# An attention and expert layer on one core: norm variances and shifts on GpSimd, scatters in halves, late picks on VectorE, new orders of work

## The chip, the core and the metric

The kernel runs on one core of a Trainium2 chip. Its engines work side by side, each through its own list of instructions in order, and wait for one another by semaphores: TensorE (PE in the profile, its weight loads PEld), VectorE (DVE), ScalarE (ACT), GpSimd (POOL) and SyncE (SP), which here only issues loads and stores. The metric is the time of one execution on the device in microseconds (us). The kernel before takes 452.13 us, the median of three runs (451.61 to 452.96).

## The reference

8192 tokens of width 128 come as 128 sequences of 64. Each token is normalised, attends (causally, inside its sequence) to a context that serves as keys and values, and the result is added to it. The sum is normalised again and goes through a layer of experts: a router picks two of eight for each token, and one shared expert works on all of them.

```python
x = x + xattn(layernorm(x), ctx, ctx)        # softmax(q k^T / sqrt(128), causal) v, 64 x 64 per sequence
h = layernorm(x)
logits = h @ gate_w.T                        # 8 experts
idx = top_k(logits + beta, 2); c = sigmoid(logits[idx])
x = x + sum_k c_k * down[idx_k](silu(gate[idx_k] h) * (up[idx_k] h))   # width 128 -> 256 -> 128
      + shared_down(silu(shared_gate h) * (shared_up h))
```

All of it is in float32.

## The kernel before, in words

**Stages.** In the first stage, some 205 us, the tokens go through in 16 groups of 512 (`G`); a group is four tiles of 128 tokens (`GT`). What a group needs runs over all engines, and the engines are several groups apart from each other. In the second stage the tokens lie in DRAM, sorted by their pair of experts, and 78 steps each work on a tile of 128 of them with that pair's weights. The change doesn't edit the second stage, but for one semaphore.

**A group's way through the first stage.** `load_x`, `load_c` fetch it (SyncE). `statistics(g, 0)` on VectorE takes mean and variance of each row. The variance plus epsilon (`variances`, L902, VectorE) is raised to -1/2 (`powers`, L441, GpSimd), and the mean times that is the shift (`shifts`, L907, VectorE). Two of the four tiles are normalised on GpSimd (`normalise_x`, L448; the first four groups on VectorE, `normalise_first`, L890), which needs no shift, and two on ScalarE (`shift_x`, L668), which does. TensorE transposes the tiles (`transpose_xn`, L1433), ScalarE copies them back, TensorE takes the scores (`mask_scores`, `score`, L1448), VectorE their row maximum (`row_max`, L915), ScalarE the exponentials, TensorE transposes these and applies them to the context (`attend`, L1473), and VectorE adds the result to `x` (`residual`, L930). `statistics(g, 1)` on that sum leads to the second norm: its variance and shift are made in one instruction with those of the first norm three groups ahead (`LEAD`), so `variances(j)`, `powers(j)`, `shifts(j)` serve the first norm of group j and the second one of group j - 3. ScalarE normalises (`normalise`, L659), TensorE transposes and routes (`transpose_xn2`, L1485, `route`, L1493, `turn_logits`, L1499), VectorE chooses two experts (`bias_logits`, `choose`), GpSimd multiplies the choice by the tanh of the logits (`pick`, L465), VectorE sums that to the two weights (`weights`, L983). TensorE numbers the tokens within each pair's list (`ranks`, L1514), VectorE makes row numbers of it (`slots`, L988), and GpSimd scatters the four tiles' rows to their places in DRAM by four indirect DMAs (`scatter`, L478). Beside that the shared expert works on the same rows (`shared_gate_mm`, `shared_up_mm`, `hidden`, `shared_down_mm`, `sum_up`).

**What sets the order.** Every engine's list is written out by hand: single calls for the first groups, a loop over two groups at a time, single calls again for the last. Nothing is reordered while it runs. Buffers set further bounds: `x` has five (`RX`), so the load of group g waits for the residual of group g - 5 (`load_x`); `c` has four; the sorted rows' staging has seven.

**End of the first stage.** After the last ranks TensorE reads out how long each list is (`list_ends`, L1555), VectorE makes the table of tiles (`tile_table`), TensorE spreads it (`spread_table`), VectorE writes it out as numbers (`slot_tables`), and SyncE loads tiles from the rows it names, once all scatters have landed.

## Time and profile before

| | |
|---|---|
| median of three runs | 452.13 us |
| the profiled execution | 451.35 us, of which its span 449.6 |
| PE, busy in the span | 395.8 us (88%) |
| DVE | 295.7 us (66%) |
| ACT | 236.7 us (53%) |
| POOL | 251.6 us (56%) |
| granted TensorE clock, mean | 0.978 |
| chain that ended last | PE 53%, issue 3%, DVE 3%, another core or an unknown queue 2% |

The span runs from the first instruction to the last; the rest of the execution's time lies around it. The granted clock is a share of 2.4 GHz. Most of TensorE's time in the chain lies in the second stage (gate and up products of the tiles, L1609, 30%; down products, L1633, 16%).

### The profile page before, as it was taken

The numbers are of one execution on the slowest core, as the hardware profiler recorded it, in microseconds if no ns is written. First come the engines' busy times: TensorE is split into PE (matmuls) and PEld (weight loads), VectorE is DVE, ScalarE is ACT, GpSimd is POOL, SyncE is SP. The second block draws the span as 40 slices with busy tenths as digits, with TensorE's granted clock in tenths as the row PEclk, the third lists the DMA queues.
The fourth block names the chain that finished last, engine by engine and source line by source line (L and its number), as shares of the span: only waits on it lengthen the run. The fifth ranks groups of instructions, "written<-read, shape, count | busy, mean of one in ns | idle before, by whom it ended". The sixth has DMA issues, their size and how long they took to land.

```text
span 449.6 us, 11090 instructions
## 1 busy us (share of the span) xinstructions
PE 395.8 (88%) x3321; PEld 325.6 (72%) x3321; DVE 295.7 (66%) x1308; ACT 236.7 (53%) x558; POOL 251.6 (56%) x275
## 2 busy tenths in 40 slices
PE   8868788979797868889687979999999999999994
PEld 3435555546473544558677869999999999999993
DVE  4986777676867758666365537666667776666663
ACT  3686666666666755423433546555422246655650
POOL 6636666575666565643687887555540004555564
PEclk9999998989989999999799999999999999999998
DMA  7953434666231211124655786333433212332232
GB/s 244 321 171 96 120 119 140 199 202 212 75 139 55 70 48 50 61 65 116 117 94 82 80 96 90 54 48 50 55 44 70 67 33 29 51 49 32 19 31 24
DMA packets 43049, 41.78 MB, mean 93 GB/s; under 512 B 5688, under 2 KB 31808, under 8 KB 42992
## 3 DMA queue, kind: packets, MB, share of 16 engines
q1 hardware_dynamic: 30864, 30.69, 23.9%
q0 software_dynamic: 12128, 10.40, 17.0%
q8 instruction: 28, 0.46, 0.4%
q14 instruction: 29, 0.24, 0.2%
HBM read 24.17 MB, written 16.90 MB: 91 GB/s over the span
## 4 chain that ended last, share of the span: by engine, by line
PE 53%; issue 3%; DVE 3%; another core or an unknown queue 2%; POOL 1%; ACT 1%; POOLq 0%; DVEq 0%; ACTq 0%
PE gu_pair L1609 30%; PE bank L1633 16%; PE bank L1575 2%; PE bank L1548 2%; DVE t_hid L1171 1%; PE bank L1536 1%; PE bank L1527 1%; POOL out L529 1%; ACT rows L659 0%; PE gu_pair L1822 0%; PE gu_pair L1493 0%; POOL sorted_rows L478 0%; POOL rstd L441 0%; DVE x L930 0%
## 5 line engine op out<-in xcount | busy, mean ns | idle before, releaser
L529 POOL DMA_INDIRECT out<-t_out,tile_in x64 | 100.2, 1566 | 104.2 <-DVE t_out L1211 96.1
L1609 PE MATMUL gu_pair<-tile_T,W_slot 128*128 128x128 f32 x1024 | 127.2, 278 | 1.0 <-ACT tile_T L727 0.5
L1609 PEld LDWEIGHTS gu_pair<-tile_T,W_slot 128*128 128x128 f32 x1024 | 121.4, 194 | 1.6 <-issue 1.5
L756 ACT ACTIVATE t_silu<-gu_pair 128x512 f32<-128x512 f32 (+1 forms) x78 | 46.4, 594 | 121.6 <-PE gu_pair L1609 109.0
L1171 DVE SCALAR_TENSOR_TENSOR t_hid<-t_silu,gu_pair 128x512 f32<-128x512 f32 (+1 forms) x78 | 53.2, 683 | 63.5 <-PE gu_pair L1609 29.0
L1633 PE MATMUL bank<-W_down,t_hid 128*128 (+1 forms) x620 | 84.3, 279 | 11.8 <-DVE t_hid L1171 9.8
L1633 PEld LDWEIGHTS bank<-W_down,t_hid 128*128 128x128 f32 x620 | 76.5, 194 | 14.4 <-issue 14.4
L478 POOL DMA_INDIRECT sorted_rows<-rows,slot x64 | 63.5, 993 | 21.4 <-issue 18.4
L746 ACT ACTIVATE W_slot<-W 128x512 f32 x128 | 73.1, 622 | 3.4 <-DVE slot_pair L1062 2.0
L441 POOL TENSOR_TENSOR rstd<-var_eps,minus_half 128x8 f32<-128x8 f32 (+1 forms) x19 | 27.9, 1467 | 39.5 <-DVE var_eps L902 39.5
L1548 PE MATMUL bank<-shared_dn,hid 128*128 128x128 f32 x256 | 35.9, 295 | 3.7 <-issue 2.3
L1548 PEld LDWEIGHTS bank<-shared_dn,hid 128*128 128x128 f32 x256 | 33.3, 208 | 7.3 <-issue 6.3
L489 POOL DMA_INDIRECT left_in<-sorted_rows,left_index x27 | 26.1, 968 | 17.2 <-DVE left_index L1089 9.3
L1536 PE MATMUL bank<-xn_T,shared_gu 128*128 128x512 f32 x64 | 35.2, 632 | 0.6 <-ACT silu_g L723 0.6
L1527 PE MATMUL bank<-xn_T,shared_gu 128*128 128x512 f32 x64 | 33.0, 603 | 0.0
L930 DVE SCALAR_TENSOR_TENSOR x<-gu_pair,inv_sum,x_sb 128x128 f32<-128x128 f32 x64 | 18.0, 344 | 18.8 <-remote 13.5
L659 ACT ACTIVATE rows<-x,shift,rstd 128x128 f32<-128x128 f32 x64 | 26.3, 485 | 4.5 <-DVE shift L907 4.3
L1609 PE MATMUL gu_pair<-tile_T,W 128*128 128x128 f32 x216 | 26.4, 275 | 0.0
L1609 PEld LDWEIGHTS gu_pair<-tile_T,W 128*128 128x128 f32 x216 | 25.2, 192 | 0.0
L1211 DVE SCALAR_TENSOR_TENSOR t_out<-bank,t_weight,t_part 128x128 f32<-128x128 f32 x64 | 22.5, 351 | 2.3
L1002 DVE TENSOR_TENSOR hid<-silu_g,bank 128x512 f32<-128x512 f32 x32 | 21.6, 677 | 3.1 <-issue 2.7
L1121 DVE COPY tile_T<-bank 128x128 f32<-128x128 f32 (+1 forms) x76 | 23.3, 307 | 0.0
(158 smaller groups left out, 550.3 us busy)
## 6 DMA issues: line engine op xcount, KB each, us to landing
tile_in<-sorted_rows SPq DMA_DIRECT2D x91, 66.5 KB
x_sb<-x SPq DMA_DIRECT2D x16, 256.0 KB, 4.3
c_T<-ctx_cols SPq DMA_DIRECT2D x16, 256.0 KB
c_sb<-ctx SPq DMA_DIRECT2D x16, 256.0 KB, 3.9
out<-acc SPq DMA_DIRECT2D x16, 256.0 KB
sorted_rows<-padding SPq DMA_DIRECT2D x1, 2128.0 KB, 13.0
sorted_rows<-left_in SPq DMA_DIRECT2D x27, 66.5 KB
sorted_rows<-rows,slot POOLq DMA_INDIRECT x64
```

Of the source, the lines that this page charges most:

```text
L441: e.tensor_tensor(rstd[:, j % 2, n], var_eps[:, n], minus_half[:, n], ALU.pow).then_inc(s_rstd, 1)
L478: e.indirect_dma_start(sorted_rows, bass.IndirectOffsetOnAxis(ap=slot[:, g % RR, i:i + 1], axis=0), rows[:, g % RR, i, :], None).then_inc( ...
L529: e.indirect_dma_start(out_flat, bass.IndirectOffsetOnAxis(ap=tile_in[:, tiles_of(i)[0] % NR, ID:ID + 1].bitcast(I32), axis=0), t_out[:, q ...
L659: r = e.activation(rows[:, g % RR, i, 0:D], x2[:, g % RG, i], ACT.Identity, bias=shift[:, (g + LEAD) % 2, 1, i:i + 1], scale=rstd[:, (g + ...
L746: r = e.activation(W_slot[:, q % TX, h], W[:, bass.ds(experts[q][h] * WN, WN)], ACT.Copy)
L756: e.activation(t_silu[:, 0:n * M], gate_up_pair[i % 2][0][:, 0:n * M], ACT.Silu).then_inc(s_t_silu, 1)
L1171: e.scalar_tensor_tensor(out=t_hid[:, i % 2, 0:n * M], in0=t_silu[:, 0:n * M], scalar=0.5, in1=gate_up_pair[i % 2][1][:, 0:n * M], op0=ALU ...
L1527: e.matmul((G0, G1)[m], shared_gu[:, 0, m * P:(m + 1) * P], xn2_T[:, g % RT], start=True, stop=True).then_inc(s_gate[m], 1)
L1536: e.matmul((U0, G0)[m], shared_gu[:, 1, m * P:(m + 1) * P], xn2_T[:, g % RT], start=True, stop=True).then_inc(s_up[m], 1)
L1548: r = e.matmul(Y[:, i * D:(i + 1) * D], hid[:, g % 2, m, i * P:(i + 1) * P], shared_dn[:, m], start=(m == 0), stop=(m == MC - 1), skip_gro ...
L1609: r = e.matmul(bank[:, c:c + P], w, tile_T[:, i % TX, tile], start=True, stop=True, skip_group_check=True)
L1633: r = e.matmul(y, t_hid[:, i % 2, c:c + P], w, start=(m == 0), stop=(m == MC - 1), skip_group_check=True)
```

## The change

`x` gets seven buffers and its loads are issued two groups further ahead, the first ones in another order. `variances` and `shifts` move from VectorE to GpSimd: there the negative mean is kept beside the variance, and the shift is its product with the power. From group 4 on GpSimd normalises one tile in place of two and ScalarE three. `scatter` takes a half, two DMAs a call, and other work stands between halves. For the last three groups the pick is made on VectorE (`pick_late`). The three loads of the experts' weights share one semaphore. The lists of all engines are written anew; shown are the loops of GpSimd, VectorE and TensorE (ScalarE's is changed in the same manner) and GpSimd's end.

```diff
-        RX, RC, RR, RG, RT = 5, 4, 7, 4, 4
+        RX, RC, RR, RG, RT = 7, 4, 7, 4, 4
...
+        minus_mean = sb("minus_mean", [P, 2, GT])
...
             load_x(0)
-            load_c(0)
             load_x(1)
             e.dma_start(router[:], gate_w).then_inc(s_router_in, 16)
+            load_c(0)
+            load_x(2)
             load_c(1)
-            load_x(2)
+            load_x(3)
...
-                if it + 3 < G:
-                    load_x(it + 3)
+                if it + 5 < G:
+                    load_x(it + 5)
...
+            def variances(j):
+                n = norms(j)
+                if j < G:
+                    e.wait_ge(s_moments[0], j + 1)
+                if j >= LEAD:
+                    e.wait_ge(s_moments[1], j - LEAD + 1)
+                if j:
+                    e.wait_ge(s_shift, j)
+                    e.wait_ge(s_rstd, j)
+                e.tensor_scalar(minus_mean[:, n], moments[:, j % 2, n, :, 0], -1.0, None, ALU.mult).then_inc(s_var_eps, 1)
+                e.tensor_scalar(var_eps[:, n], moments[:, j % 2, n, :, 1], EPS, None, ALU.add).then_inc(s_var_eps, 1)
...
+            def shifts(j):
+                n = norms(j)
+                e.wait_ge(s_rstd, j + 1)
+                e.tensor_tensor(shift[:, j % 2, n], minus_mean[:, n], rstd[:, j % 2, n], ALU.mult).then_inc(s_shift, 1)
...
-                for i in range(GT // 2):
-                    r = e.tensor_scalar(xn[:, i], x_sb[:, g % RX, i], moments[:, g % 2, 0, i, 0:1],
-                                        rstd[:, g % 2, 0, i:i + 1], ALU.subtract, ALU.mult)
-                r.then_inc(s_normal[0], 1)
+                e.tensor_scalar(xn[:, 0], x_sb[:, g % RX, 0], moments[:, g % 2, 0, 0, 0:1],
+                                rstd[:, g % 2, 0, 0:1], ALU.subtract, ALU.mult).then_inc(s_normal[0], 1)
...
-                for i in range(GT):
+                for i in range(half * GT // 2, (half + 1) * GT // 2):
                     e.indirect_dma_start(
...
-                for i in range(GT // 2, GT):
+                for i in range(GT // 2 if g < FIRST else 1, GT):
                     r = e.activation(xn[:, i], x_sb[:, g % RX, i], ACT.Identity,
...
+            def pick_late(g):
+
+                e.wait_ge(s_is_chosen, g + 1)
+                e.wait_ge(s_tanh, g + 1)
+                e.wait_ge(s_weights, g)
+                e.tensor_tensor(picked[:, :, :, 0:E], is_chosen[:, :, :, :],
```

The loops, two groups a turn, in the order in which the engine works (for VectorE and TensorE several calls to a line):

```diff
 GpSimd
-            for g in range(1, 7, 2):
-                token_numbers(g + 5)
-                powers(g + 5)
-                normalise_x(g + 5)
-                pick(g + 1)
-                scatter(g)
-                token_numbers(g + 6)
-                powers(g + 6)
-                normalise_x(g + 6)
-                scatter(g + 1)
-                pick(g + 2)
+            for g in range(2, 6, 2):
+                scatter(g, 1)
+                pick(g + 1)
+                normalise_x(g + 5)
+                scatter(g + 1, 0)
+                token_numbers(g + 3)
+                variances(g + 6)
+                powers(g + 6)
+                shifts(g + 6)
+                token_numbers(g + 4)
+                pick(g + 2)
+                scatter(g + 1, 1)
+                normalise_x(g + 6)
+                scatter(g + 2, 0)
+                variances(g + 7)
+                powers(g + 7)
+                shifts(g + 7)
 VectorE
-            for g in range(1, 7, 2): statistics(g+3,1) statistics(g+6,0) variances(g+6) bias_logits(g+2) choose(g+2)
-                shifts(g+6) hidden(g+1,0) slots(g+2) inverse_sums(g+4) hidden(g+1,1) sum_up(g) residual(g+4)
-                statistics(g+4,1) row_max(g+5) statistics(g+7,0) variances(g+7) bias_logits(g+3) choose(g+3)
-                weights(g+2) shifts(g+7) inverse_sums(g+5) sum_up(g+1) slots(g+3) hidden(g+2,1) weights(g+3)
-                hidden(g+2,0) row_max(g+6) residual(g+5)
+            for g in range(2, 6, 2): slots(g+2) inverse_sums(g+4) sum_up(g) row_max(g+5) residual(g+4)
+                statistics(g+4,1) bias_logits(g+3) choose(g+3) sum_up(g+1) hidden(g+2,0) slots(g+3) hidden(g+2,1)
+                statistics(g+8,0) inverse_sums(g+5) weights(g+3) residual(g+5) statistics(g+5,1) row_max(g+6)
+                statistics(g+9,0) bias_logits(g+4) choose(g+4) hidden(g+3,0) weights(g+4) hidden(g+3,1)
 TensorE
-            for g in range(1, 7, 2): mask_scores(g+4) score(g+4) attend(g+3) transpose_xn2(g+2) shared_gate_mm(g+1,0)
-                route(g+2) shared_up_mm(g+1,0) transpose_probs(g+4) turn_logits(g+2) shared_down_mm(g)
-                transpose_xn(g+5) shared_up_mm(g+1,1) ranks(g+2) mask_scores(g+5) shared_gate_mm(g+2,1) attend(g+4)
-                transpose_xn2(g+3) shared_gate_mm(g+2,0) score(g+5) route(g+3) shared_down_mm(g+1) turn_logits(g+3)
-                shared_up_mm(g+2,1) shared_gate_mm(g+3,1) transpose_xn(g+6) transpose_probs(g+5) ranks(g+3)
-                shared_up_mm(g+2,0)
+            for g in range(2, 6, 2): route(g+2) shared_up_mm(g+1,0) shared_up_mm(g+1,1) turn_logits(g+2)
+                shared_down_mm(g) shared_gate_mm(g+2,1) transpose_xn(g+5) transpose_probs(g+4) ranks(g+2)
+                transpose_xn2(g+3) mask_scores(g+5) score(g+5) attend(g+4) route(g+3) shared_gate_mm(g+2,0)
+                turn_logits(g+3) shared_down_mm(g+1) shared_up_mm(g+2,0) transpose_probs(g+5) transpose_xn(g+6)
+                ranks(g+3) shared_up_mm(g+2,1) shared_gate_mm(g+3,1) mask_scores(g+6) attend(g+5)
+                transpose_xn2(g+4) shared_gate_mm(g+3,0) score(g+6)
 GpSimd, the end
-            powers(18)
-            scatter(13)
-            pick(14)
-            scatter(14)
-            pick(15)
-            scatter(15)
+            variances(18)
+            powers(18)
+            shifts(18)
+            scatter(13, 1)
+            scatter(14, 0)
+            scatter(14, 1)
+            scatter(15, 0)
+            scatter(15, 1)
```

After the last ranks TensorE had two matrix products and a down-projection ahead of `list_ends`; now one product is.

## Rows read from the trace of the kernel before

**Rows 1.** Busy us by stretch: PE, PEld, DVE, ACT, POOL; granted clock, DMA share, GB/s.
```profile
281.00:441.00 160.00, 160.00 (x1437) 160.00 (x1436) 104.68 (x335) 79.22 (x142) 67.07 (x44) 1.00 0.32 45
60.23:83.77 23.54, 20.16 (x165) 12.76 (x164) 17.20 (x97) 15.49 (x44) 15.37 (x19) 0.93 0.49 159
0.00:34.39 34.39, 28.49 (x231) 14.62 (x232) 25.30 (x165) 21.70 (x69) 18.75 (x61) 1.00 0.77 241
```

**Rows 2.** VectorE in order of time, residuals: start, us, instruction, [idle before, releaser].
```profile
40.66 1.13 DVE L930 SCALAR_TENSOR_TENSOR x<-gu_pair,inv_sum,x_sb 128x128 f32<-128x128 f32 x4 [1.78 <-remote]
...
83.77 1.12 DVE L930 SCALAR_TENSOR_TENSOR x<-gu_pair,inv_sum,x_sb 128x128 f32<-128x128 f32 x4 [0.71 <-PE gu_pair L1473]
...
176.52 1.13 DVE L930 SCALAR_TENSOR_TENSOR x<-gu_pair,inv_sum,x_sb 128x128 f32<-128x128 f32 x4 [1.51 <-remote]
```

**Rows 3.** What VectorE waited for, 34.39 to 176.52: us, times, longest.
```profile
DVE x L930 <- remote: 13.5, 7, 2.5
DVE neg_max L915 <- remote: 8.8, 6, 2.4
DVE list_next L988 <- PE gu_pair L1514: 5.6, 5, 2.0
DVE x L930 <- PE gu_pair L1473: 5.1, 6, 1.9
DVE neg_max L915 <- PE gu_pair L1448: 2.2, 2, 1.3
```

**Rows 4.** TensorE in order of time, an attend in the loop.
```profile
81.99 0.67 PE L1473 MATMUL gu_pair<-c_sb,probs_T 64*64 64x128 f32 x16
```

**Rows 5.** GpSimd in order of time, scatters: the first, and two of a later group.
```profile
34.86 1.24 POOL L478 DMA_INDIRECT sorted_rows<-rows,slot  x1 [0.70 <-issue]
...
81.75 1.09 POOL L478 DMA_INDIRECT sorted_rows<-rows,slot  x1 [0.18 <-issue]
83.14 0.97 POOL L478 DMA_INDIRECT sorted_rows<-rows,slot  x1 [0.30 <-issue]
```

**Rows 6.** TensorE and VectorE in order of time, the attention of group 0.
```profile
12.88 0.67 PE L1473 MATMUL gu_pair<-c_sb,probs_T 64*64 64x128 f32 x16
...
13.65 1.13 DVE L930 SCALAR_TENSOR_TENSOR x<-gu_pair,inv_sum,x_sb 128x128 f32<-128x128 f32 x4
```

**Rows 7.** VectorE in order of time, two waits of the start.
```profile
6.35 0.16 DVE L907 SCALAR_TENSOR_TENSOR shift<-moments,rstd 128x4 f32<-128x4 f32 x1 [1.24 <-POOL rstd L441]
...
26.84 0.87 DVE L873 BATCH_NORM_STATS2 stats<-x_sb 128x6 f32<-128x128 f32 x4 [1.55 <-DMA x_sb<-x]
```

**Rows 8.** Groups by line: busy us, mean ns of one, idle before, releasers.
```profile
L907 DVE SCALAR_TENSOR_TENSOR shift<-moments,rstd 128x8 f32<-128x8 f32 (+1 forms) x19 | 3.0, 159 | 3.3 <-POOL rstd L441 3.2
...
L448 POOL TENSOR_SCALAR xn<-x_sb,moments,rstd 128x128 f32<-128x128 f32 x24 | 19.0, 794 | 5.7 <-PE gu_pair L1433 5.3
L465 POOL TENSOR_TENSOR picked<-is_chosen,tanh_l 128x64 f32<-128x64 f32 x16 | 5.2, 326 | 3.3 <-DVE is_chosen L965 2.5 <-DVE rows L983 0.5
...
L553 POOL MEMSET minus_half<- 128x8 f32 x1 | 0.1, 105 | 0.1
...
L668 ACT ACTIVATE xn<-x_sb,shift,rstd 128x128 f32<-128x128 f32 x32 | 13.9, 482 | 5.4 <-DVE shift L907 5.4
```

**Rows 9.** In order of time, the end: weights of group 15, last scatter, `list_ends`.
```profile
192.85 0.23 DVE L983 TENSOR_REDUCE rows<-picked 128x8 f32<-128x72 f32 x1 [1.48 <-POOL picked L465]
...
193.85 1.00 POOL L478 DMA_INDIRECT sorted_rows<-rows,slot  x1 [1.03 <-issue]
...
193.43 0.30 PE L1555 MATMUL gu_pair<-list_next,last_row 128*128 128x28 f32 x2
```

**Rows 10.** Chain of waits where the tiles begin: start, us, what.
```profile
212.25 5.71 another core or an unknown queue
```

**Rows 11.** Busy us of each engine and granted clock, a stretch right after.
```profile
218.11:224.94 6.83, 6.07 (x28) 6.07 (x29) 3.82 (x12) 3.27 (x6) 4.17 (x4) 0.50 0.51 97
```

More of the change, by code:

```diff
@@ new lines, in gpsimd_program @@
+            powers(4)
+            shifts(4)
+            normalise_x(4)
+            pick(0)
+            scatter(0, 0)
+            variances(5)
+            powers(5)
+            shifts(5)
+            pick(1)
+            scatter(0, 1)
+            scatter(1, 0)
+            variances(6)
+            powers(6)
+            shifts(6)
+            normalise_x(5)
+            scatter(1, 1)
+            pick(2)
+            normalise_x(6)
+            scatter(2, 0)
+            variances(7)
+            powers(7)
@@ new lines, in vector_program @@
+            statistics(8, 0)
+            bias_logits(3)
+            inverse_sums(5)
+            choose(3)
+            sum_up(1)
+            hidden(2, 1)
+            slots(3)
+            hidden(2, 0)
+            weights(3)
+            row_max(6)
+            residual(5)
+            statistics(5, 1)
+            hidden(3, 0)
+            bias_logits(4)
+            choose(4)
+            statistics(9, 0)
+            hidden(3, 1)
+            weights(4)
+            for g in range(2, 6, 2):
@@ L1311, in vector_program @@
+                hidden(g + 3, 0)
+                weights(g + 4)
+                hidden(g + 3, 1)
+            slots(8)
+            inverse_sums(10)
+            sum_up(6)
+            row_max(11)
+            residual(10)
             statistics(10, 1)
-            statistics(13, 0)
-            variances(13)
+            statistics(14, 0)
             bias_logits(9)
+            sum_up(7)
             choose(9)
-            shifts(13)
-            hidden(8, 0)
-            slots(9)
             inverse_sums(11)
@@ L1347, in vector_program @@
[L1347 to L1349 removed]
+            residual(13)
+            statistics(13, 1)
+            row_max(14)
+            bias_logits(12)
             weights(11)
[L1351 to L1357 removed]
             choose(12)
             hidden(11, 0)
+            slots(12)
+            hidden(11, 1)
@@ L1700, in tensor_program @@
+            attend(4)
+            route(3)
+            shared_gate_mm(2, 0)
+            shared_up_mm(2, 0)
+            transpose_xn(6)
+            turn_logits(3)
+            shared_down_mm(1)
+            transpose_probs(5)
+            shared_up_mm(2, 1)
+            mask_scores(6)
+            shared_gate_mm(3, 1)
+            ranks(3)
+            transpose_xn2(4)
+            score(6)
+            attend(5)
+            shared_gate_mm(3, 0)
+            for g in range(2, 6, 2):
                 route(g + 2)
```

541 lines of the change are left out of this document (286 added, 255 removed).

## The prediction

> **What bounds the kernel now.** I read the stages first, then who waits for whom, then two stretches in order of time. From 281 to 441 us (the tiles) TensorE is busy for all of its 160.00 us [rows 1]; the change leaves that stage alone. So a gain or a loss arises in the first 205 us, while rows are normalised, attended, routed and scattered. There no engine is full: in one turn of the loop (two groups, 60.23 to 83.77, 23.54 us) TensorE is busy 20.16, VectorE 17.20, ScalarE 15.49, GpSimd 15.37 [rows 1]. From the residual of group 3 (40.66) to that of group 15 (176.52) it is 135.86 / 12 = 11.32 us a group [rows 2].
>
> What makes a turn longer than any engine's work is in the waits. Between 34.39 and 176.52 VectorE's residual waited 13.5 + 5.1 us for `attend`, its row maximum 8.8 + 2.2 for `score`: 29.6 us in 21 waits, against 5.6 for the ranks [rows 3]. "Remote" there means that the semaphore rose long after the recorded end of the matmuls. In time order: an `attend` is recorded from 81.99 for 0.67 us [rows 4], and its reader starts at 83.77, after 0.71 us of idle [rows 2], 1.1 us behind that end. GpSimd's scatter DMAs of a group stand exactly there: the first from 81.75 to 82.84, the second from 83.14, then one each 1.27 us (0.97 and a gap of 0.30), four in all [rows 5]. Before there is any scatter (the first starts at 34.86 [rows 5]) the same matmuls, from 12.88 for 0.67 us, let their reader go at 13.65, 0.1 us after their end [rows 6]. So I read: results that fall into a run of scatters come late, by about 0.7 us of waiting when one DMA stands before them, by up to 2.5 [rows 3] when several do. TensorE works in order, so what follows is late too.
>
> The Trainium skill (SBUF — State Buffer, Who interferes with whom) states that a DMA never contends with a compute engine. By that rule the late results would have a cause other than the scatters, cutting a scatter in two would move nothing on TensorE, and the sum would end where the second rival does. The contrast of rows 5 and 6 speaks against it here, yet one trace doesn't exclude a coincidence of place in the loop.
>
> **The change, part by part.** Times are against the profiled execution: span 449.60, 1.75 more around it, 451.35 in all; the median of the runs shown is 0.78 above that.
>
> *Start.* `x` in seven buffers: VectorE's statistics at 26.84 waited 1.55 us for the `x` of group 5, whose load waits for a buffer to come free [rows 7]. With seven it is fetched at the start: -1.55 (bounds -1.55, and 0 if something else is late there). The price is on SP's queue: one `x` (256 KB) more stands ahead of `c` of group 0, at 241 GB/s [rows 1] some 1.1 us. With it `c` ends 1 MB down the queue, 4.4 us at that rate, while the `attend` of group 0 runs at 12.88 [rows 6]; between lie the statistics, the norm and the transposes, which hide it; bare it would be +1.1. The padding of the scattered rows falls 512 KB (2.2 us) behind, under the time to the first scatter at 34.86 [rows 5].
>
> *Variances and shifts to GpSimd.* Removed from VectorE: 19 variances and 19 shifts, 159 ns each by the shifts' row [rows 8], which take their engine about 0.09 because neighbours overlap. Early on VectorE also stood 1.24 us for the power at 6.35 [rows 7], and about as long for the next one; statistics of groups 1 and 2 now stand there. On GpSimd each norm gains three short operations. The trace has none of this shape there; the nearest are a 128x8 memset at 105 ns and a 128x64 product at 326 ns [rows 8]; I take 0.15 each, nearer to the first, whose size it is. Two of them lengthen the chain to the first attention, +0.3; the rest comes off a VectorE that is nearly full until 34 us (25.30 busy of 34.39, the first microseconds empty [rows 1]): ten instructions by 0.09 are 0.9. Net -0.6 (bounds +0.65, if the two cost 0.326 and the relief is worth nothing; -3.4, if both early waits count). Queued behind GpSimd's new wait for the moments stand the power, the shift and the next scatter; the power waited for the same moments before, through the variance, so there is no new place of waiting. In the loop the 0.18 a group off VectorE counts only where VectorE itself is late; I take half: -0.1 a group, 12 groups, -1.2 (0 to -2.4).
>
> *Three norm tiles on ScalarE.* Twelve groups by one more tile of 482 ns, and one of 794 ns less on GpSimd [rows 8]. ScalarE is idle for 8.05 us of a turn [rows 1]. 0 (bounds 0 and +5.8, all twelve exposed). Per turn GpSimd gives 2 x 0.79 and takes 6 x 0.15: still about 15.
>
> *Scatters by halves, with the new orders.* Same 64 DMAs. A half puts at most two DMAs (2.5 us) ahead of a late result. Of the 21 waits 8 were named (5.1 and 2.2 us, mean 0.91) and 13 remote (22.3, mean 1.72) [rows 3]. If each long one became a short one, 13 x 0.81 = 10.5 us go. But two halves a group are twice as many places to be caught, and the gaps are short: in the loop a pick (0.33) and one tile (0.79) lie between [rows 8]. Bounds -10.5 and, with one short wait more a group, 12 x 0.91 = +10.9. I take a third of the gain, -3.5: the new orders will bring `attend` and `score` clear of a half sometimes, not always, and the run behind which a result is released is shorter wherever it falls. The edits of order without a price of their own (hidden products, ranks, down-projections moved by a place or two) go in here: what they win or lose is a wait of the same list.
>
> *Late picks on VectorE and the end.* VectorE's weights of group 15 waited 1.48 us for GpSimd's pick, which stood behind a scatter; the last scatter starts at 193.85 after 1.03 us idle [rows 9]. On VectorE the pick (0.33 at most, GpSimd's own [rows 8]) waits for the tanh instead, and behind it stand the weights, the slots and the shared experts' products; I allow 0.5 for that. `list_ends`, recorded at 193.43 [rows 9], moves ahead of one down-projection and one gate product, so the table that opens the tiles comes earlier, but TensorE must still finish the same shared matmuls before its first tile. Gain 1.48 + 1.03 for the two waits, less 0.5 and 0.33, rounded to -1.5 (0, if the shared matmuls end last anyway; -4, if the table's path and both waits all count). The merged semaphore for the experts' weights waits for loads that are issued beside groups 7 to 9 and first used at 205: 0.
>
> Sum: -1.55 - 0.6 - 1.2 + 0 - 3.5 - 1.5 = -8.35; 451.35 - 8.35 = 443.0, and with the 0.78 a median of 443.8. Late next are the ranks (5.6 us in 5 waits [rows 3]) and TensorE itself.
>
> **Rivals.**
> *Slower: more places to be caught.* Each group has two runs of scatters in place of one, and each catches `attend` or `score` for a short 0.91 us, in TensorE's in-order queue: +10.9, against -1.55 - 0.6 - 1.2 - 1.5 = -4.85, gives 457.4, median 458.2. It decides from 4.85 / 12 = 0.40 us more a group. For it: the gap between halves (0.33 + 0.79) is no longer than the lateness. Against: number and time of the DMAs are the same.
> *The lateness isn't the scatters'.* Halves give nothing, the rest remains: 446.5, median 447.3. For it: a turn repeats one order, so a late matmul meets the same neighbours each time. Against: rows 6.
> *All long waits shorten.* -10.5 in place of -3.5: 436.0, median 436.8. For it: VectorE's 6.34 us of idle a turn [rows 1]. Against: ranks and TensorE's 20.16 are close behind.
> *No change: the gain is lost where the tiles begin.* There the chain of waits holds 5.71 us put down to nothing that is profiled [rows 10], and right behind that idle time TensorE ran 6.83 us at the lower of its two levels, 1.2 GHz, granted 0.50 [rows 11]. What hangs there are results beside gathers and loads whose times count from the end of this stage; a second such hang costs 5.71 + 6.83 / 2 = 9.1: 443.0 + 9.1 = 452.1, median 452.9. For it: nothing in the change protects that place. Against: the gathers start from the same events in the same order.
>
> **How the numbers follow.** Forecast 0.43, with its own range 438 to 450; slower 0.20; not the scatters' 0.17; all long waits 0.11; no change 0.09. The range goes down past the third rival to 434, as the bounds of the start and the end add up to some 5 us more than taken, and up to 457, which leaves out about half of the slower case. A run of this kernel can tell about 0.3% (1.4 us) from no change. Faster: 0.43 + 0.17 + 0.11 = 0.71, less 0.01 for the forecast's own upper tail: 0.70; within 0.3%: 0.09 + 0.01 = 0.10; slower: 0.20.
>
> **What would show it.** Start: no wait for `x` near 27 us, the first scatter some 2 us earlier. Loop: under 11 us a group from residual 3 to residual 15, waits for `attend` and `score` under 27 us, none over 2. If their number rises above 21 and their sum above 30, the slower rival holds; if the sum stays and the group is shorter, it was the orders. End: no wait for a pick, the last scatter within 0.4 us of the one before it. Tiles: one hang of 5 to 6 us, as now. The prediction is wrong if a group takes 11.3 us or more, or if ScalarE's third tile or GpSimd's short operations (over 0.33 us each) are what others wait for.

## Result: the kernel after, and its profile

The changed kernel takes 431.97 us (430.22 to 435.23, 10 runs), the kernel before 452.63 on the same chip: a ratio of 0.9563, 95% interval 0.9530 to 0.9596. That is 4.4% faster and below the range that was forecast. In the profiled execution the span went from 449.60 to 432.1 us, by 17.5, where the sum had 8.35.

The residuals of the changed kernel, VectorE in order of time (columns as in [rows 2]):

```profile
36.50 1.13 DVE L1025 SCALAR_TENSOR_TENSOR x<-gu_pair,inv_sum,x_sb 128x128 f32<-128x128 f32 x4 [0.16 <-PE gu_pair L1574]
...
117.38 1.13 DVE L1025 SCALAR_TENSOR_TENSOR x<-gu_pair,inv_sum,x_sb 128x128 f32<-128x128 f32 x4 [2.47 <-remote]
...
157.16 1.12 DVE L1025 SCALAR_TENSOR_TENSOR x<-gu_pair,inv_sum,x_sb 128x128 f32<-128x128 f32 x4 [0.32 <-PE gu_pair L1574]
```

| stretch (us) | before | after | difference | forecast |
|---|---|---|---|---|
| start to the residual of group 3 | 40.66 | 36.50 | -4.16 | -2.15 |
| that to the residual of group 15 ("the loop" below) | 135.86 | 120.66 | -15.20 | -4.7 |
| that to the first gather of the tiles | 31.40 | 32.53 | +1.1 | -1.5 |
| first gather to the end of the span | 241.7 | 242.4 | +0.7 | 0 |

The gain is the loop's, and it is three times the forecast. What VectorE waited for between 36.5 and 157.16, which answers to [rows 3]:

```profile
DVE neg_max L1010 <- remote: 5.0, 4, 2.1
DVE x L1025 <- remote: 5.0, 2, 2.5
DVE neg_max L1010 <- PE gu_pair L1549: 3.9, 4, 1.2
DVE x L1025 <- PE gu_pair L1574: 1.4, 3, 0.8
DVE list_next L1092 <- PE gu_pair L1615: 1.3, 5, 0.4
```

The waits for `attend` and `score` fell from 29.6 us in 21 [rows 3] to 15.3 in 13. Two of those left are of over 2 us for `attend` (the longest 2.50) and two for `score`, where the prediction had none over 2. Busy time of the engines in the loop, for before and after (columns as in [rows 1]), and before in the three stretches of it with a granted clock of 0.50:

```profile
40.66:176.52 135.86, 112.91 (x950) 72.18 (x951) 98.30 (x550) 89.25 (x256) 87.19 (x103) 0.96 0.39 123
74.75:78.16 3.41, 3.41 (x12) 2.26 (x12) 2.83 (x27) 2.88 (x8) 1.78 (x3) 0.50 0.98 340
98.64:102.06 3.42, 3.42 (x15) 2.61 (x14) 2.95 (x27) 2.67 (x6) 1.67 (x1) 0.50 1.04 350
122.54:125.95 3.41, 3.41 (x16) 3.03 (x16) 3.20 (x27) 3.01 (x6) 1.78 (x2) 0.50 0.73 265
```

```profile
36.50:157.16 120.66, 110.75 (x981) 71.80 (x981) 96.83 (x529) 94.59 (x272) 90.41 (x132) 0.99 0.44 136
```

Before, TensorE stood idle for 22.95 us of the loop, after for 9.91. Each of the three slow stretches comes behind an idle time. Here is the first: ScalarE, then TensorE, of the kernel before, in order of time:

```profile
73.46 0.60 ACT L702 ACTIVATE xn_T<-gu_pair 128x512 f32<-128x512 f32 x1 [2.52 <-remote]
74.11 0.43 PE L1493 MATMUL gu_pair<-xn_T,router_T 128*32 128x128 f32 x8 [2.07 <-issue]
```

ScalarE's copy of TensorE's transposes waits 2.52 us, and the `route` that reads the copy finds TensorE idle for 2.07 us (2.10 and 2.08 ahead of the other two stretches).

After the change the long waits that are left fall where GpSimd still issues several scatters almost in one run. Here is the one ahead of 117.38, first TensorE, then GpSimd, in order of time:

```profile
113.50 0.67 PE L1574 MATMUL gu_pair<-c_sb,probs_T 64*64 64x128 f32 x16
```

```profile
111.66 1.09 POOL L495 DMA_INDIRECT sorted_rows<-rows,slot  x1 [0.20 <-issue]
113.05 0.97 POOL L495 DMA_INDIRECT sorted_rows<-rows,slot  x1 [0.30 <-issue]
114.04 0.34 POOL L481 TENSOR_TENSOR picked<-is_chosen,tanh_l 128x64 f32<-128x64 f32 x1
114.54 0.99 POOL L495 DMA_INDIRECT sorted_rows<-rows,slot  x1 [0.16 <-issue]
115.84 0.97 POOL L495 DMA_INDIRECT sorted_rows<-rows,slot  x1 [0.30 <-issue]
```

The `attend` is recorded up to 114.17. Its reader starts at 117.38, 0.57 us after the last of the four DMAs (116.81).

### The profile page after: what moved, and what is told of

It reads as the page before. It is cut to its first block, busy times and chain, and to the rows that moved or that the text cites. A ratio compares the mean times of both kernels' runs of the same rounds, so it can differ in the third digit from the quotient of the medians.

```text
span 432.1 us, 11130 instructions
## 1 busy us (share of the span) xinstructions
PE 392.9 (91%) x3325; PEld 325.5 (75%) x3325; DVE 292.4 (68%) x1273; ACT 240.3 (56%) x570; POOL 255.6 (59%) x317
## 4 chain that ended last, share of the span: by engine, by line
PE 65%; POOL 9%; issue 8%; DVE 8%; another core or an unknown queue 4%; ACT 3%; POOLq 1%; DVEq 0%; ACTq 0%
PE gu_pair L1710 30%; PE bank L1734 16%; PE bank L1649 3%; POOL rstd L455 3%; POOL sorted_rows L495 3%; PE bank L1628 3%; PE bank L1637 2%; PE bank L1676 2%; PE bank L1526 2%; ACT rows L734 2%; PE gu_pair L1586 2%; DVE t_hid L1275 1%; PE gu_pair L1549 1%; DVE x L1025 1%
## 5 line engine op out<-in xcount | busy, mean ns | idle before, releaser
L1710 PE MATMUL gu_pair<-tile_T,W_slot 128*128 128x128 f32 x1024 | 129.0, 279 | 1.8 <-issue 1.0
L495 POOL DMA_INDIRECT sorted_rows<-rows,slot x64 | 64.6, 1009 | 22.0 <-issue 20.3
L1649 PEld LDWEIGHTS bank<-shared_dn,hid 128*128 128x128 f32 x256 | 32.0, 203 | 3.8 <-issue 3.8
L1649 PE MATMUL bank<-shared_dn,hid 128*128 128x128 f32 x256 | 33.9, 289 | 1.0 <-DVE hid L1106 0.9
L1637 PE MATMUL bank<-xn_T,shared_gu 128*128 128x512 f32 x64 | 33.5, 617 | 1.4 <-ACT silu_g L798 1.4
L1628 PE MATMUL bank<-xn_T,shared_gu 128*128 128x512 f32 x64 | 33.5, 610 | 0.0
```

The lines of the kernel that those rows point to most:

```text
L495: e.indirect_dma_start(sorted_rows, bass.IndirectOffsetOnAxis(ap=slot[:, g % RR, i:i + 1], axis=0), rows[:, g % RR, i, :], None).then_inc( ...
L1628: e.matmul((G0, G1)[m], shared_gu[:, 0, m * P:(m + 1) * P], xn2_T[:, g % RT], start=True, stop=True).then_inc(s_gate[m], 1)
L1637: e.matmul((U0, G0)[m], shared_gu[:, 1, m * P:(m + 1) * P], xn2_T[:, g % RT], start=True, stop=True).then_inc(s_up[m], 1)
L1649: r = e.matmul(Y[:, i * D:(i + 1) * D], hid[:, g % 2, m, i * P:(i + 1) * P], shared_dn[:, m], start=(m == 0), stop=(m == MC - 1), skip_gro ...
L1710: r = e.matmul(bank[:, c:c + P], w, tile_T[:, i % TX, tile], start=True, stop=True, skip_group_check=True)
```

## Experiments

"Loop" is the stretch from the residual of group 3 to that of group 15, "end" that from there to the first gather, both in the profiled execution; ratios are to the kernel before, timed on the same chip in the same series. The kernel before took 452.6 to 459.4 us in these series. Kernels without a ratio were run once. The series ran on several chips, so ratios are compared by their intervals; loops and starts are of one execution each. In "single DMAs" with the picks on VectorE and the old orders, the first two of a group's four scatters stand in a row again, as the pick between them is gone.

| kernel | residual 3 | loop | end | ratio (95%) |
|---|---|---|---|---|
| before | 40.66 | 135.86 | 31.40 | 1 |
| changed | 36.50 | 120.66 | 32.53 | 0.956 (0.953-0.960) |
| changed, whole scatters | 37.63 | 141.86 | 32.65 | 0.999 (0.995-1.003) |
| before, halves | 38.22 | 118.16 | 39.86 | 0.963 (0.960-0.966) |
| before, fills for scatters | 37.15 | 103.74 | | |
| changed, fills for scatters | 36.51 | 105.86 | | |
| before, plain DMAs, GpSimd | 38.78 | 103.78 | | |
| before, plain DMAs, spread | 37.36 | 103.77 | | |
| before, plain DMAs, SyncE | 39.25 | 103.73 | | |
| before, halves, late picks | 39.03 | 119.58 | 34.82 | 0.960 (0.950-0.969) |
| changed, norms on VectorE | 37.91 | 123.43 | 31.07 | 0.957 (0.949-0.966) |
| changed, `x` in five buffers | 41.23 | 131.40 | 29.81 | 0.976 (0.967-0.986) |
| changed, two norm tiles back | 36.59 | 125.17 | 30.83 | 0.966 (0.959-0.972) |
| before, single DMAs | 38.30 | 124.00 | 36.98 | 0.970 (0.961-0.979) |
| the same, picks on VectorE | 39.20 | 115.91 | 35.05 | 0.953 (0.948-0.959) |
| before, halves, picks on VectorE | 38.23 | 119.14 | 39.37 | 0.965 (0.957-0.972) |
| changed, steady list | 36.31 | 124.90 | 29.89 | 0.958 (0.952-0.965) |
| the same, picks on VectorE | 36.98 | 126.86 | 30.26 | 0.966 (0.958-0.974) |
| the same, single DMAs | 38.27 | 135.89 | 34.91 | 0.998 (0.994-1.002) |
| before, single DMAs, picks on VectorE, seven `x` | 36.99 | 113.97 | 35.82 | 0.955 (0.949-0.961) |

### Halves without the rest, the rest without halves

The changed kernel with a whole group's scatters in one run:

```diff
             def scatter(g, half):
+                if half:
+                    return
...
-                for i in range(half * GT // 2, (half + 1) * GT // 2):
+                for i in range(GT):
```

> The changed kernel with all four scatter DMAs of a group issued in one run, at the place of the first half; orders, variances on GpSimd, norm tiles and x buffers as changed. Theory A (TensorE's results are held back while scatter DMAs fly, the longer the more of them go in one run): the stretch from the residual of group 3 to that of group 15, 120.66 us in the changed kernel and 135.86 before, comes back to 128 to 138 us, with waits of over 2 us for attend or score in most groups; the whole 438 to 450. Theory B (the new orders, the shorter work on VectorE and the x buffers made the gain, not the length of the runs): the stretch stays at 119 to 124 us and the whole at 429 to 435. Theory C (the lateness has nothing to do with scatters): as B.

The loop was 141.86, beyond even theory A's range, and the ratio 0.9991: without the halves the change shows no gain, and its loop is 6.0 us worse than before. The other way round, before with GpSimd's list alone changed, to halves that stand apart:

```diff
-                powers(g + 5)
-                normalise_x(g + 5)
-                pick(g + 1)
-                scatter(g)
+                powers(g + 5)
+                scatter(g - 1, 1)
+                normalise_x(g + 5)
+                pick(g + 1)
+                scatter(g, 0)
```

> The kernel before with nothing changed but GpSimd's list: each group's scatters cut into two halves with a power or a normalisation between them, wherever the list has one. Theory A (length of the run of scatters): the stretch from the residual of group 3 to that of group 15 falls from 135.86 to 121 to 130 us, the long waits for score and attend from 29.6 to 10 to 18 us, the whole to 436 to 447. Theory B (orders and work moved off VectorE): 133 to 138 us, the whole 449 to 456. Theory C (lateness not the scatters'): as B.

The loop was 118.16, below theory A's range and 2.5 us shorter than the changed kernel's own; the ratio was 0.9632. VectorE's waits and the busy times of this loop:

```profile
DVE rows L996 <- POOL picked L465: 5.1, 4, 2.1
DVE x L943 <- remote: 3.4, 2, 2.3
...
DVE x L943 <- PE gu_pair L1486: 2.4, 5, 1.2
```

```profile
38.22:156.38 118.16, 107.15 (x954) 67.79 (x951) 97.86 (x549) 89.92 (x258) 86.84 (x100) 1.00 0.45 141
```

The 13.5 + 5.1 us for `attend` of [rows 3] are 5.8 here, and the row maximum waits 0.3 us once. TensorE's idle time fell from 22.95 to 11.01, its busy time from 112.91 to 107.15; the granted clock is 1.00 throughout. The three stretches at 0.50 last 10.24 us, in which TensorE was busy throughout; if it did half the work in them, they explain 5.1 of those 5.76. The end grew by 8.5. A cut also moves half of the scatters to another place in the list; no run here changes the length of a run without its place.

### Is it the scatters?

Before and changed, each with a fill (a write of a constant over an unused tile) of 1 us in the place of every scatter, and all scatters behind the loop. The sorted rows need 16 buffers for that; the kernel before, below, had seven:

```diff
-        RX, RC, RR, RG, RT = 5, 4, 7, 4, 4
+        RX, RC, RR, RG, RT = 5, 4, 16, 4, 4
...
-                    e.indirect_dma_start(
-                        sorted_rows, bass.IndirectOffsetOnAxis(ap=slot[:, g % RR, i:i + 1], axis=0),
-                        rows[:, g % RR, i, :], None).then_inc(s_scattered[g % RR], 16)
...
+                    e.memset(idle[:], 0.0).then_inc(s_idled, 1)
```

> The kernel before with a 1-us fill of an unused tile by GpSimd in the place of each scatter DMA of the loop, and all 64 scatters issued one after the other behind the loop (rows, slots and numbers kept in 16 buffers); the result is whole, the end is longer by some 40 to 60 us, and only the loop is read. Theory A: VectorE's waits for score and attend between 34 and 177 us fall from 29.6 to under 6 us, none over 1.2, and the stretch from the residual of group 3 to that of 15 from 135.86 to 105 to 118 us, about 9 to 9.8 us a group. Theory B or C (the lateness comes from other transfers or from TensorE itself): the stretch stays within 4 us of 135.86.

> The changed kernel with the same exchange: fills of 1 us in the loop, all 64 scatters behind it; only the loop is read. Theory A: the stretch from the residual of group 3 to that of 15 falls from 120.66 to 106 to 116 us, no wait for attend or score over 1.2 us, and the difference to the kernel before with the same exchange is under 5 us of the 15.2: nearly all that the change gained there was lateness of TensorE's results behind scatters. Theory B (orders and moved work): this one keeps 10 us or more of its lead on the kernel before with the same exchange. Theory C: the stretch stays within 4 us of 120.66.

The loops were 103.74 and 105.86: theory A, and more of it than the range had. The buffers don't explain it: in the loop of the kernel before no wait for a free one is listed; ScalarE, which fills them, waits there only for shifts, 1.7 us in all. ScalarE's waits for TensorE that are marked remote, 28.7 us in 12 before, are none with fills, like VectorE's. The scatters cost the loop 32.1 us before and 14.8 after, and without them the changed kernel's loop is 2.1 us the slower. In the kernel before with fills, TensorE is busy nearly all the time:

```profile
37.15:140.89 103.74, 103.13 (x954) 67.89 (x951) 96.85 (x550) 89.23 (x257) 85.53 (x102) 1.00 0.41 131
```

### What in a scatter?

Three kernels move the same 128 rows of 532 bytes in the loop without lists of addresses (scatters behind the loop again): by GpSimd to consecutive rows, by GpSimd to rows 28 apart, by SyncE to consecutive rows (with fills on GpSimd). The edit of the first:

```diff
-                    e.indirect_dma_start(
-                        sorted_rows, bass.IndirectOffsetOnAxis(ap=slot[:, g % RR, i:i + 1], axis=0),
-                        rows[:, g % RR, i, :], None).then_inc(s_scattered[g % RR], 16)
+                    e.dma_start(sorted_rows[P + STRIDE * N + (g * GT + i) * P:P + STRIDE * N + (g * GT + i + 1) * P, :],
+                                rows[:, g % RR, i, :]).then_inc(s_idled, 16)
```

> The kernel before with each scatter DMA of the loop exchanged for a plain DMA of the same 128 rows of 532 bytes, issued by GpSimd at the same place but to consecutive rows that nothing reads; the 64 scatters themselves come behind the loop, as in the runs with fills, and only the loop is read. Theory A (TensorE's results wait while GpSimd's own DMAs run, indirect or not): the stretch from the residual of group 3 to that of 15 is 125 to 140 us, near the 135.86 with scatters. Theory B (only the indirect DMAs, with their addresses made from a list, do it): 103 to 110, near the 103.74 with fills.

> As the run with plain DMAs from GpSimd in the place of the scatters, but the 128 rows go 28 rows (14.9 KB) apart in memory, as a scatter's rows lie spread; only the loop is read. Theory A (the indirect form holds TensorE's results, not where the rows go): the stretch from the residual of group 3 to that of 15 is 103 to 107 us, as with consecutive rows (103.78). Theory B (the spread of the destinations, by slower writes): 115 to 140 us.

> The kernel before with fills of 1 us on GpSimd in the place of the scatters, all scatters behind the loop, and for each group four plain DMAs of the same 128 rows of 532 bytes issued by SyncE behind the group's store; only the loop is read. Theory A (it is GpSimd's DMAs): the stretch from the residual of group 3 to that of 15 stays at 103 to 108 us. Theory B (it is the traffic of such rows, whoever issues it): 120 to 140 us.

103.78, 103.77 and 103.73 us, with 161, 161 and 160 GB/s in the loop against 131 with fills. Neither the traffic, nor that GpSimd issues it, nor rows that lie apart hold TensorE's results. What is left is the indirect form. A plain DMA also takes GpSimd less time; groups by line, of the first of the three:

```profile
L479 POOL DMA_DIRECT2D sorted_rows<-rows x64 | 35.7, 562 | 5.8 <-DVE slot L1000 3.1 <-DVE rows L988 1.7 <-issue 1.0
```

That is 0.56 us against about 1.0 for a scatter [rows 5]. It isn't what frees the loop: the fills took about as long as scatters (GpSimd was busy for 85.53 us of that loop, 87.19 before) and gave the same 103.74.

The rule weighed in the prediction, the Trainium skill's (SBUF — State Buffer, Who interferes with whom) that a DMA never contends with a compute engine, agrees with these plain DMAs: 103.73 to 103.78 against 103.74 with fills. Read as the prediction read it, as a rule on late results, it doesn't agree with the scatters: 135.86. There the measurement decides.

### The other parts, one by one

Variances and shifts of the changed kernel back on VectorE, here for one norm, first GpSimd's list, then VectorE's:

```diff
-            variances(5)
             powers(5)
-            shifts(5)
...
             statistics(2, 1)
+            variances(5)
             bias_logits(1)
             choose(1)
+            shifts(5)
```

> The changed kernel with variances and shifts back on VectorE, each variance right behind the statistics that complete it, its shift two or three calls later; all else as changed. Theory A (the loop is set by what waits for TensorE's results, VectorE has slack): the stretch from residual 3 to 15 stays at 119 to 123 us and the whole within 2 us of the changed kernel; the start to residual 3 changes by under 1 us. Theory B (VectorE's work is the bound of a group, 0.3 us of it a group come back, and a shift waits for a power of over 1 us): 124 to 130 us, the whole 4 to 10 us longer.

The loop is 2.8 us longer, just past theory A's range, and the residual of group 3 comes 1.4 us later, but the end is shorter and the ratio is 0.9574: no difference that these runs can tell. `x` in five buffers, with the loads of before:

```diff
-        RX, RC, RR, RG, RT = 7, 4, 7, 4, 4
+        RX, RC, RR, RG, RT = 5, 4, 7, 4, 4
-                if it + 5 < G:
-                    load_x(it + 5)
+                if it + 3 < G:
+                    load_x(it + 3)
```

> The changed kernel with x in five buffers and the loads in the order of the kernel before. Theory A (the sum of the prediction): a wait of 1 to 2 us for x near 27 us is back, the residual of group 3 comes 1 to 2 us later, the loop is unchanged at 119 to 123, the whole 1 to 3 us longer. Theory B (seven buffers also uncouple the loads from the residuals inside the loop): the loop takes 124 to 130 us and the whole is 4 to 10 us longer.

Theory B, and a loop beyond its range: 131.40 us, with the residual of group 3 at 41.23, 4.7 us later, since the new order of VectorE asks for `x` four groups ahead and finds it unloaded:

```profile
DVE stats L982 <- DMA x_sb<-x: 12.2, 5, 3.9
```

Two of four normalised tiles on GpSimd again:

```diff
-                e.tensor_scalar(xn[:, 0], x_sb[:, g % RX, 0], moments[:, g % 2, 0, 0, 0:1],
-                                rstd[:, g % 2, 0, 0:1], ALU.subtract, ALU.mult).then_inc(s_normal[0], 1)
+                for i in range(GT // 2):
+                    r = e.tensor_scalar(xn[:, i], x_sb[:, g % RX, i], moments[:, g % 2, 0, i, 0:1],
+                                        rstd[:, g % 2, 0, i:i + 1], ALU.subtract, ALU.mult)
+                r.then_inc(s_normal[0], 1)
```

> The changed kernel with two of the four tiles of a normalised group on GpSimd again (one there and three on ScalarE in the changed kernel) from group 4 on. Theory A (the prediction's 0: neither GpSimd nor ScalarE is the bound): the stretch from residual 3 to 15 at 119 to 123 us, the ratio to the kernel before within 0.952 to 0.962. Theory B (what stands behind scatters in GpSimd's list decides, and 0.8 us more there a group makes shifts, picks and scatters later): 124 to 132 us, ratio 0.963 to 0.985. Theory C (ScalarE has less to do): 115 to 118.5 us.

Theory B: the loop is 4.5 us longer, the ratio 0.9655 (its interval still touches the changed kernel's). In the loop ScalarE's rows wait 9.6 us for GpSimd's shifts, against 3.6 in the changed kernel. Halves on the old orders, with the picks of groups 13 to 15 moved from GpSimd's list to VectorE's:

```diff
-            pick(15)
             scatter(14, 0)
...
+            pick_late(15)
             weights(15)
```

> The kernel before with its scatters cut into halves, as in the run before, and now also the picks of groups 13 to 15 on VectorE, right ahead of their weights. Theory A (the picks queued behind runs of scatters on GpSimd are what made the end of the halves-only kernel long: 39.86 us from the residual of group 15 to the first gather against 32.5 in the changed kernel): that stretch falls to 31 to 35 us, the loop stays at 117 to 121, the ratio to the kernel before comes to 0.943 to 0.957. Theory B (the new orders of the other engines shorten the end): the stretch stays at 37 to 41 us and the ratio at 0.959 to 0.967.

The end fell to 34.82, as A had it, but the ratio 0.9595 (0.950 to 0.969) can't be told from halves alone, and with every pick on VectorE the end was 39.37 again (below). What shortens the end is not settled. With the old orders every kernel with cut scatters has an end of 34.8 to 39.9 us; with the new orders all have 29.8 to 32.7, but for the one with single DMAs (34.9). So against halves alone the rest of the change gains 7.3 us at the end and 1.7 at the start, and loses 2.5 in the loop.

### Shorter runs still

Single DMAs, each followed by other work of GpSimd, and then also every pick on VectorE, in single DMAs and in halves:

```diff
-                scatter(g - 1, 1)
-                normalise_x(g + 5)
+                scatter(g - 1, 2)
+                normalise_x(g + 5, 0)
+                scatter(g - 1, 3)
+                normalise_x(g + 5, 1)
```

> The kernel of the run above with each group's scatters issued one DMA at a time, a power, one tile of a normalisation or a pick between any two wherever the list has one. Theory A (lateness grows with the length of the run, so single DMAs hold results for under 1 us): the stretch from the residual of group 3 to that of 15 falls from 118 to 108 to 115 us, the whole by 3 to 8 us against the kernel with halves. Theory B (each scatter DMA costs its share wherever it stands, or what counts is that GpSimd's normalised tiles come later): 117 to 125 us, no gain or a loss of up to 6 us.

> The kernel before with single scatter DMAs between GpSimd's other work, as in the run with single DMAs, but with every pick on VectorE, so that no pick is queued behind a scatter. Theory A (single DMAs did shorten the lateness, and the loss was the 13.7 us of waits for picks behind them): the stretch from the residual of group 3 to that of 15 falls from 124.0 to 108 to 115 us, the ratio to the kernel before to 0.935 to 0.955. Theory B (single DMAs hold TensorE's results as often as they are issued, the waits for picks only showed it): 118 to 125 us, ratio 0.957 to 0.975.

> The kernel before with its scatters in halves and every pick on VectorE; the partner with single DMAs took 115.91 us from the residual of group 3 to that of 15, ratio 0.953. Theory A (length of the run decides, and halves leave one result in two groups late by 2 us): 116.5 to 120 us, ratio 0.953 to 0.962. Theory B (with no pick behind a scatter it does not matter how they are cut): 112 to 116.4 us, ratio 0.945 to 0.953.

Loops of 124.00, 115.91 and 119.14. In the first the waits for picks ate the gain:

```profile
DVE rows L1068 <- POOL picked L466: 13.7, 5, 3.5
```

With the picks elsewhere the shorter runs (two single DMAs and a pair in each group) are 3.2 us better than halves. The loop of 115.91 lies just past theory A's range, the halves' in the range of theirs: length seems to count, but less than between four and two. On the changed kernel I continued the loop's pattern of GpSimd to the end, in place of its runs of 4 and 6 DMAs:

```diff
-            scatter(8, 0)
-            pick(9)
-            scatter(8, 1)
-            variances(14)
+            scatter(8, 1)
+            pick(9)
+            normalise_x(13)
+            scatter(9, 0)
+            variances(14)
```

> The changed kernel with GpSimd's list continued to the end in the pattern of its loop (variance, power, shift, second half of one group, pick, normalise, first half of the next), in place of the written-out list from group 12 on, whose runs of 4 and 6 scatter DMAs stood behind the two longest groups, 12.02 and 14.60 us. Theory A (length of the run): these groups fall to 9 to 11.5 us, the stretch from residual 3 to 15 from 120.66 to 114 to 118, the whole 2 to 6 us shorter. Theory B (what counts there is that a half waits for its variances and powers): stretch 119 to 124, the whole within 2 us, or longer.

> The changed kernel with GpSimd's steady list to the end and every pick on VectorE. Theory A (with the steady list alone the loop took 124.9 us since VectorE waited 11.7 us for picks queued behind scatters): the stretch from residual 3 to 15 falls to 111 to 117 us, the ratio to the kernel before to 0.935 to 0.952. Theory B (the lateness only moves from one wait to the next): 119 to 125 us, ratio 0.954 to 0.965.

> The kernel of the run above with single scatter DMAs, a variance, a power with its shift, a normalised tile or a number between any two. Theory A (length of the run): the stretch from residual 3 to 15 at 108 to 114 us, 2 to 5 under the halves, ratio 0.925 to 0.945. Theory B (a power queued behind one more scatter makes the shift, and ScalarE with it, late): 115 to 122 us, not faster than the halves.

Theory A failed three times: 124.90, 126.86, 135.89 us. The waits for `attend` and `score` did fall in the first, from 15.3 us to 7.2, but VectorE then waited 11.7 us for picks (0.9 in the changed kernel). With the picks away ScalarE waited for the shifts, which the change had put behind the scatters; ScalarE's waits with halves, then with single DMAs:

```profile
ACT rows L736 <- POOL shift L460: 10.6, 4, 5.1
```

```profile
ACT rows L768 <- POOL shift L460: 22.3, 11, 6.4
```

Last, single DMAs on the old orders, picks on VectorE, and `x` in seven buffers:

```diff
-        RX, RC, RR, RG, RT = 5, 4, 7, 4, 4
+        RX, RC, RR, RG, RT = 7, 4, 7, 4, 4
```

> The kernel before with single scatter DMAs and every pick on VectorE (0.953 of the kernel before, residual of group 3 at 39.20, loop to that of 15 115.91), and now x in seven buffers with the loads of the changed kernel. Theory A (the prediction's step: seven buffers take away a wait near 27 us and nothing else, as the old order asks for x no more than three groups ahead): the residual of group 3 at 37 to 38.2, the loop at 114 to 118, the ratio 0.947 to 0.953. Theory B (they also loosen the loop): loop 108 to 113, ratio 0.93 to 0.945. Theory C (the start has its spread of a microsecond anyway and x is not late there): residual of group 3 at 38.3 to 39.5, ratio 0.951 to 0.958.

Residual 3 at 36.99, loop 113.97, ratio 0.9548 (0.949 to 0.961): each just outside theory A's range, the ratio inside theory C's. In the profiled executions seven buffers gave 2.2 us at the start and 1.9 in the loop; the ratios, 0.953 without them and 0.955 with them, show no gain. The kernel is level with the changed one and keeps the old orders, the variances on VectorE and two tiles on GpSimd; no run beat the changed kernel by more than the intervals.

## Why the prediction was wrong

*The reading was right.* That scatters hold TensorE's results back, and that the loop is longer than any engine's work for that reason, was borne out by the fills and the plain DMAs. That longer runs hold them longer fits halves against whole groups, though place changed with length. The rival by which the lateness isn't the scatters' falls with them; the slower rival falls with the waits, 13 where it wanted more than 21.

*The step that failed is the term "scatters by halves with the new orders, -3.5".* Halves alone took 17.7 us off the loop, beyond even the bound of -10.5. Three things in it were wrong. First, I took a third of the gain since two halves would be "twice as many places to be caught"; in fact the waits for `attend` went from 13 [rows 3] to 7, and those for `score` from 8 to one: 6.1 us in 8 waits are left of 29.6 in 21. Second, I counted VectorE's waits alone. ScalarE's remote waits, 28.7 us in 12 before and 10.3 in 5 with halves, hold TensorE itself, as the rows at 73.46 and 74.11 show: `route` waited 8.1 us in four such waits before and has none of note with halves. Third, I left out the clock. TensorE ran at 1.2 GHz in place of 2.4 behind three of these waits, which cost some 5.1 us by the sum above; the prediction priced this loss only where the tiles begin [rows 11], though the same trace holds these three stretches. TensorE's idle time fell by 11.9 us. That this is near the 10.5 of the third rival (436.8) is chance: the 10.5 was made of 13 waits of VectorE that were to become shorter, and most of them went.

*"New orders" had the wrong sign in the loop.* The rest of the change, with the new orders in it, makes the loop longer and not shorter: on fills the changed kernel's loop is 2.1 us longer, with halves on both 2.5, with whole scatters 6.0. Halves are worth 21.2 us on the new orders and 17.7 on the old.

*Start.* No `x` wait near 27 us, as forecast. But -4.16 is not all the terms': the residual of group 3 had itself waited 1.78 us for a late result [rows 2], and halves or single DMAs on the old start had it at 38.22 to 39.20 in five runs. From there the start terms are left with 1.7 to 2.7 us, against 2.15; but fills on either start differ by 0.64 only (37.15 and 36.51), and plain DMAs on the old start had it at 37.36 to 39.25. So the runs bear out a gain at the start, not its size. The first scatter starts 5.5 us earlier (29.36 against 34.86), where some 2 were expected. Seven buffers, priced at 1.55, gave 2.2 on the old orders (39.20 to 36.99, one execution each), about the spread of that start; VectorE's waits for `x` ahead of it fell from 4.2 to 2.2 us. In the changed kernel they are worth far more, 10.7 us of the loop and 4.7 ahead of it, as the new order cannot do without them. One edit priced alone, at the one wait where it showed, missed what another edit would ask of it.

*Short operations on GpSimd.* Estimated at 0.15 us each; groups by line of the changed kernel:

```profile
L443 POOL TENSOR_SCALAR minus_mean<-moments 128x8 f32<-128x8 f32 (+1 forms) x19 | 4.9, 258 | 12.5 <-issue 6.6 <-DVE moments L992 4.1 <-POOL pair_e L523 0.7
L444 POOL TENSOR_SCALAR var_eps<-moments 128x8 f32<-128x8 f32 (+1 forms) x19 | 4.6, 240 | 1.6
L460 POOL TENSOR_TENSOR shift<-minus_mean,rstd 128x8 f32<-128x8 f32 (+1 forms) x19 | 3.9, 205 | 1.4
```

0.70 us a norm, not 0.45; under the bound of 0.326 each. The gain I gave them in the loop, -1.2, can't be told from nothing. That there is "no new place of waiting" was wrong where GpSimd's list falls behind: ScalarE waits 3.6 us for shifts in the changed kernel's loop, and 22.3 in that of the new orders with single DMAs.

*Third tile on ScalarE.* Put at 0, with bounds of 0 and +5.8; putting two back made the loop 4.5 us longer in one execution. So the third tile on ScalarE is no loss, and may be a gain. Neither engine was full, but GpSimd works in order, and what it does ahead of a shift or a scatter makes that late.

*End.* Forecast -1.5, measured +1.1. The waits that were priced did go: none for a pick is left, and group 15's scatters start after 0.61 us of idle time behind group 14's (1.03 before; 0.4 was expected). But they weren't what ended the stage. In the changed kernel the scatters are all issued by 174.82, and the first gather is at 189.69. In between TensorE waits for the table, the clock falls right behind, and the gathers wait for VectorE's index, which stands behind the last `sum_up`; that one waits 2.16 us for TensorE's down-projection. TensorE in order of time, the stretch after, and GpSimd's first gather, of the changed kernel:

```profile
176.26 0.88 PE L1661 MATMUL gu_pair<-ident,table 128*128 128x64 f32 x6 [1.88 <-DVE table L1158]
```

```profile
177.94:181.35 3.41, 3.41 (x14) 2.59 (x13) 1.80 (x7) 1.68 (x4) 0.00 (x0) 0.50 0.29 96
```

```profile
189.69 1.00 POOL L506 DMA_INDIRECT left_in<-sorted_rows,left_index  x1 [14.87 <-DVE left_index L1193]
```

*Tiles.* One hang, as forecast, a little longer than its 5 to 6 us; the chain of waits has 6.32 us where [rows 10] had 5.71:

```profile
193.45 6.32 another core or an unknown queue
```

## What to carry to other kernels

Where an engine's results come late beside one kind of instruction, put fills of equal length in its place and move it behind the loop: one run gives the whole cost (32.1 us here), before any guess at which share a cut wins back. Look at the waits of every engine that reads the late results, and at the granted clock behind TensorE's idle time: three idle times of 2.07 to 2.10 us here were followed by 3.41 us at half the clock, while one of 2.23 us in the changed kernel (115.57 to 117.80) wasn't. Then break up the runs only as far as the list allows: on an engine that works in order, every pick, shift or tile queued behind a scatter is late by it, and that took back what shorter runs had won in four kernels here.

## What the runs showed of the hardware

TensorE's results came late beside GpSimd's indirect DMAs and not beside plain ones of the same bytes, whoever issued them: 135.86 us of loop against 103.73 to 103.78. The kernels at 103.73 to 103.78 also had their scatters behind the loop and 16 buffers for the sorted rows. By which path an indirect DMA holds the results is open. A plain DMA of 128 rows took GpSimd 0.56 us, an indirect one about 1.0.
